# Centering folded into a TensorE product, and a recurrence run two steps further ahead, in a four-layer fp32 kernel

## The edit

The mean of a head's 8 features is no longer taken off by VectorE (a reduction and a subtraction for each half chunk): the products that turn the result to tokens on partitions multiply by a matrix that also takes off the mean, in place of the identity, and ScalarE copies the centred result out of PSUM. The new matrix of 128 x 640 is one more input, loaded behind the RWKV weights. The second of the two products has 256 columns instead of 128.

`AHEAD = 2` puts each step two slots earlier against the pieces of `before` and `after`: the first two steps lie in the last two slots of the pieces that prepare chunk 0, and the last two slots of the loop have none. The wait for the low part of v is split by halves. `after` is reordered: the two halves of the turn are separate pieces. Smaller moves: the first two pieces of RWKV begin one step of the MLP earlier; the split of an attention's last norm is done inside its last unit; behind the loop GpSimd makes the low parts of the next layer's weights before the shift of the mixing, and the bias goes behind the next layer's start.

```diff
 FIRST_PIECES = 2
+FIRST_STEP = CHUNKS * MT - 1 - FIRST_PIECES
+AHEAD = 2
...
 # TensorE
-                    if j == 0:
-                        pe.wait_ge(S["l1_vlo"], KT * (c + 1))
+                    if j % S8 == 0:
+                        pe.wait_ge(S["l1_vlo"], KT * c + j // S8 + 1)
...
                             for k in range(KT):
-                                mm(out[:, k * P:(k + 1) * P], rku[c % 2][:, k, tok], ident, start=(i + k == 0), stop=False,
+                                mm(out[:, k * P:(k + 1) * P], rku[c % 2][:, k, tok], center_f, start=(i + k == 0), stop=False,
                                    skip_group_check=True)
                             for q in range(2):
-                                last = mm(out.rearrange("p (x q j) -> p q j x", q=2, j=4)[:, q], oS[:, q, tok], ident,
-                                          start=False, stop=(i + q == 2), skip_group_check=True)
+                                last = mm(out, oS[:, q, tok], center_s[:, q], start=False, stop=(i + q == 2), skip_group_check=True)
...
                 def after(c, j, among=MIDDLE):
-                    if j == 1:
-                        total(QUADS * c + QUADS - 1)
-                    if j == 3:
-                        tokens_first(c)
+                    if j in (3, 5):
+                        tokens_first(c, j // 2 - 1)
...
                     for j in range(FIRST_PIECES, NS):
+                        if j + 1 >= NS - AHEAD:
+                            vb(j + 1 - NS + AHEAD)
                         before(0, j)
...
-                    vb(0)
                     for n in range(CHUNKS * NS):
                         c, j = divmod(n, NS)
-                        if n + 1 < CHUNKS * NS:
-                            vb(n + 1)
-                        if j in (5, 9, 13):
-                            total(QUADS * c + (j - 5) // 4)
+                        m = n + AHEAD
+                        if m + 1 < CHUNKS * NS:
+                            vb(m + 1)
+                        if m % 4 == 1 and m > 4:
+                            total(m // 4 - 1)
...
 # ScalarE
+                    if j in (4, 6):
+                        h = j // 2 - 2
+                        act.wait_ge(S["l1_og"], 2 * c + h + 1)
+                        if c:
+                            act.wait_ge(S["l1_gn_tp"], KT * c)
+                        A(gn[:, h, :], held(("og", c, h)), ACT.Copy).then_inc(S["l1_cent"], 1)
...
 # VectorE
-                    if piece == 0:
-                        dve.wait_ge(S["l1_og"], 2 * c + h + 1)
-                        if c:
-                            dve.wait_ge(S["l1_gn_tp"], KT * c)
-                        og = held(("og", c, h)).rearrange("p (g j) -> p g j", j=S8)
-                        settle(V.tensor_reduce(gn_sum[:, h, :], og, AX, ALU.add))
-                        V.scalar_tensor_tensor(xg, gn_sum[:, h, :].unsqueeze(2).to_broadcast([P, 64, S8]), -1.0 / S8,
-                                               og, ALU.mult, ALU.add).then_inc(S["l1_cent"], 1)
...
                     for j in range(FIRST_PIECES, NS):
+                        if j == NS - AHEAD:
+                            dve.wait_ge(S["slots_zero"], 8)
+                        if j >= NS - AHEAD:
+                            step(j - NS + AHEAD)
                         before(0, j)
...
                     for n in range(CHUNKS * NS):
                         c, j = divmod(n, NS)
-                        step(n)
+                        if n + AHEAD < CHUNKS * NS:
+                            step(n + AHEAD)
...
 # GpSimd
-                        if n >= 1:
-                            weigh(n - 1)
+                        if n + AHEAD <= CHUNKS * NS:
+                            weigh(n + AHEAD - 1)
...
                     context_parts_lo(0)
+                    weights_lo(0)
+                    weights_lo(1)
                     mixing_shift(2)
                     for n in range(2):
-                        weights_lo(n)
                         value_weights_lo(n)
-                    bias(CHUNKS * L2A)
...
 # the DMA queue, and the host
                 load_weights(sp, s_wl1, wl1, "L1_m1", "L1_W")
+                sp.dma_start(center, t_center).then_inc(s_center, 16)
...
+def centering():
+
+    p, f = np.arange(P), np.arange(D)
+    parts = [np.eye(P) - (p[:, None] // S8 == p[None, :] // S8) / S8]
+    for q in range(2):
+        same = p[:, None] % 32 == f[None, :] // S8
+        parts.append(same * ((4 * q + p[:, None] // 32 == f[None, :] % S8) - 1.0 / S8))
+    return np.concatenate(parts, axis=1).astype(np.float32)
```

More of the change, by code:

```diff
@@ L136, with build @@
 NWRES = _at
-def build(nc, t_x, t_ctx, t_state, t_ltor, t_cross, t_bmask, t_cols, t_rows, t_consts, t_wres, t_mlp,
+def build(nc, t_x, t_ctx, t_state, t_ltor, t_cross, t_bmask, t_cols, t_rows, t_consts, t_center, t_wres, t_mlp,
           t_w2, t_b2, t_wo2, t_out):
@@ L167, in build @@
         rows = view(keep("rows", len(ROWS) * D), "p (r d) -> p r d", d=D)
+        center = at("center", held_to[0] - len(ROWS) * D, P + 2 * D)
+        center_f, center_s = center[:, 0:P], view(center[:, P:], "p (q n) -> p q n", q=2)
         consts_at = held_to[0]
@@ L192, in build @@
         small = keep("small", 16)
-        gn_sum = view(keep("gn_sum", 2 * 64), "p (s g) -> p s g", s=2)
         R = -(-held_to[0] // 8) * 8
@@ L345, in build @@
             sem, ("vectors_in", "w_qkv_in", "w_self_in", "w_cross_in", "w_l1_in", "w_l3_in", "preset", "masks_in", "rows_in", "state_in"))
-        s_ident, s_rows0, s_sel = sem("ident_in"), sem("first_rows_in"), sem("select_in")
+        s_ident, s_rows0, s_sel, s_center = sem("ident_in"), sem("first_rows_in"), sem("select_in"), sem("center_in")
         s_x = [sem(f"x_in{c}") for c in range(CHUNKS)]
@@ L688, in total, with tokens_first @@
                     last.then_inc(S["l1_rs_used"], 1)
-                def tokens_first(c):
+                def tokens_first(c, h):
+                    if c + h == 0:
+                        pe.wait_ge(s_center, 16)
                     pe.wait_ge(S["l1_oS"], 2 * (c + 1))
                     pe.wait_ge(S["l1_uv"], KT * (c + 1))
[L694 to L699, removed]
-                                mm(out[:, k * P:(k + 1) * P], rku[c % 2][:, k, tok], ident, start=(i + k == 0), stop=False,
-                                   skip_group_check=True)
-                            for q in range(2):
-                                last = mm(out.rearrange("p (x q j) -> p q j x", q=2, j=4)[:, q], oS[:, q, tok], ident,
-                                          start=False, stop=(i + q == 2), skip_group_check=True)
-                        last.then_inc(S["l1_og"], 1)
+                    b = take(pe, ("og", c, h), "l1_cent", 2 * c + h + 1, MIDDLE)
+                    for i in range(2):
+                        tok = slice((2 * h + i) * P, (2 * h + i + 1) * P)
+                        out = b[:, i * D:(i + 1) * D]
+                        for k in range(KT):
+                            mm(out[:, k * P:(k + 1) * P], rku[c % 2][:, k, tok], center_f, start=(i + k == 0), stop=False,
+                               skip_group_check=True)
+                        for q in range(2):
+                            last = mm(out, oS[:, q, tok], center_s[:, q], start=False, stop=(i + q == 2), skip_group_check=True)
+                    last.then_inc(S["l1_og"], 1)
                 def mix(c, i):
@@ L846, in rwkv @@
                                 mixing_in(j // 8, 1)
-                            if j in (5, 13):
+                            if j in (7, 13):
                                 mixing_out(j // 8)
@@ L853, in rwkv @@
                         yield 1
-                    after(CHUNKS - 1, 1)
                     after(CHUNKS - 1, 3)
+                    after(CHUNKS - 1, 5)
                     fronts(EARLY)
@@ L1226, in after @@
                     if j in (5, 7):
-                        h = (j - 5) // 2
+                        h = j // 2 - 2
                         act.wait_ge(S["l1_cent"], 2 * c + h + 1)
@@ L1263, in rwkv @@
                     for j in range(FIRST_PIECES, NS):
+                        if j + 1 >= NS - AHEAD:
+                            first_state(j + 1 - NS + AHEAD)
                         before(0, j)
@@ L1269, in rwkv @@
                         yield 1
-                    first_state(0)
                     for n in range(CHUNKS * NS):
                         c, j = divmod(n, NS)
-                        if n + 1 < CHUNKS * NS:
-                            first_state(n + 1)
+                        if n + AHEAD + 1 < CHUNKS * NS:
+                            first_state(n + AHEAD + 1)
                         if c:
@@ L1304, in rwkv @@
                     after(last, 2)
+                    after(last, 4)
+                    after(last, 5)
                     normed(EARLY)
-                    after(last, 5)
+                    after(last, 6)
+                    weights_hi(0)
```

(35 more changed lines are left out.)

## The computation

```python
def step(s, rkvw):
    r_t, k_t, v_t, w_t = rkvw
    a = k_t[..., :, None] * v_t[..., None, :]
    out = jnp.einsum('bhi,bhij->bhj', r_t, u * a + s)
    s = a + w_t[..., :, None] * s
    return (s, out)
_, out = jax.lax.scan(step, s0, rkvw)
og = jnp.moveaxis(out, 0, 1).reshape(b, l, h, s_)
m = og.mean(-1, keepdims=True)
va = ((og - m) ** 2).mean(-1, keepdims=True)
og = ((og - m) / jnp.sqrt(va + 1e-05)).reshape(b, l, e) * gn_w + gn_b
x1 = x + og * g @ Wo.T
xc = _ln(x1, ln2_w, ln2_b)
...
return x1 + rr * (kk @ Wfv.T)
```

## The kernel as it stood

| | |
|---|---|
| median of 3 runs | 1918.36 us (1916.91 to 1918.41) |
| profiled execution, its own time | 1919.72 us |
| its span | 1917.9 us |
| PE busy | 1843.9 us (96%) |
| DVE busy | 1113.1 us (58%) |
| ACT busy | 1045.6 us (55%) |
| POOL busy | 1000.1 us (52%) |

### Profiler output for the unedited kernel

The page is one execution under the profiler, slowest core; times in us unless marked ns, Lnnn a source line. Parts: engine busy times, 40 slices in busy tenths (PEclk is TensorE's granted clock), DMA queues, the critical chain, the costliest instruction groups (busy, mean ns, idle before and its releaser), DMA issues.

```text
span 1917.9 us, 37676 instructions
## 1 busy us (share of the span) xinstructions
PE 1843.9 (96%) x14304; PEld 1498.2 (78%) x14304; DVE 1113.1 (58%) x2100; ACT 1045.6 (55%) x1949; POOL 1000.1 (52%) x1140
## 2 busy tenths in 40 slices
PE   7999999989986999999999999999999999999999
PEld 5777789534454778888888888888888888967798
DVE  4666665489989555454444444445444547756574
ACT  4566553434344656665656656556566565346542
POOL 6777741376654544654544545445445445347530
PEclk9999999989998999999999999999999999999999
DMA  6000010000001222322332333223223310010000
GB/s 242 2 2 2 2 58 1 1 1 1 1 1 50 76 74 91 98 83 83 101 94 83 89 95 94 83 84 110 83 84 94 98 52 23 23 45 2 2 12 34
DMA packets 61841, 108.01 MB, mean 56 GB/s; under 512 B 7008, under 2 KB 42336, under 8 KB 60256
## 3 DMA queue, kind: packets, MB, share of 16 engines
q1 hardware_dynamic: 60784, 103.38, 17.1%
q10 hardware_dynamic: 880, 2.22, 0.3%
HBM read 103.47 MB, written 2.10 MB: 55 GB/s over the span
## 4 chain that ended last, share of the span: by engine, by line
PE 86%; DVE 7%; issue 3%; ACT 2%; POOL 2%; DMA 0%; DVEq 0%; SPq 0%; ACTq 0%; POOLq 0%
PE banks L866 18%; PE banks L937 9%; PE banks L894 9%; PE banks L471 7%; PE banks L629 7%; PE banks L646 7%; PE banks L926 6%; PE banks L907 3%; PE banks L480 3%; PE banks L553 3%; PE banks L539 2%; PE banks L528 2%; PE banks L510 2%; PE banks L465 2%; DVE banks L1690 1%
## 5 line engine op out<-in xcount | busy, mean ns | idle before, releaser
L2026 POOL TENSOR_TENSOR w_lo<-w2ring,w_hi 128x512 fp32r<-128x512 f32 x128 | 180.0, 1406 | 245.0 <-ACT w_hi L1150 245.0
L1843 DVE TENSOR_REDUCE nmax<-banks 128x4 f32<-128x260 f32 x128 | 54.1, 423 | 308.5 <-PE banks L907 308.5
L2109 POOL TENSOR_TENSOR wo_lo<-wo_ring,wo_hi 128x256 fp32r<-128x256 f32 x128 | 93.7, 742 | 238.6 <-ACT wo_hi L1358 238.5
L1831 DVE TENSOR_TENSOR v<-banks,dbv 128x512 f32<-128x512 f32 x128 | 88.5, 691 | 157.6 <-PE banks L894 157.5
L1358 ACT ACTIVATE wo_hi<-wo_ring 128x256 fp32r<-128x256 f32 x128 | 53.0, 417 | 186.2 <-PE banks L937 185.3
L937 PE MATMUL banks<-wo_hi,c_hi 128*128 128x256 f32 x512 | 147.1, 287 | 0.8 <-DVE c_lo L1836 0.8
L937 PE MATMUL banks<-wo_lo,c_hi 128*128 128x256 f32 x512 | 144.7, 283 | 0.0
L937 PE MATMUL banks<-wo_hi,c_lo 128*128 128x256 f32 x512 | 144.6, 282 | 0.0
L1345 ACT ACTIVATE k<-banks,cols 128x512 f32<-128x512 f32 x128 | 88.2, 689 | 80.4 <-PE banks L866 80.4
L926 PE MATMUL banks<-PT,v 128*128 128x128 f32 x1024 | 124.7, 275 | 1.0 <-issue 0.8
L926 PEld LDWEIGHTS banks<-PT,v 128*128 128x128 f32 x1024 | 119.8, 192 | 1.7 <-issue 1.2
(11 more groups left out here) (236 smaller groups left out, 5418.0 us busy)
## 6 DMA issues: line engine op xcount, KB each, us to landing
w2ring<-in_w SPq DMA_DIRECT2D x128, 384.0 KB, 3.2
b2ring<-in_b SPq DMA_DIRECT2D x128, 128.0 KB, 4.0
wo_ring<-in_wo SPq DMA_DIRECT2D x128, 128.0 KB, 3.1
mlp_w<-in_mlp SPq DMA_DIRECT2D x6, 1024.0 KB, 7.5
wl<-in_wres SPq DMA_DIRECT2D x1, 2688.0 KB, 8.7
X<-in_x_in SPq DMA_DIRECT2D x4, 512.0 KB, 11.5
wb<-in_wres SPq DMA_DIRECT2D x2, 1024.0 KB, 10.8
ctxT<-in_ctx_in SPq DMA_DIRECT2D x4, 512.0 KB, 18.8
```

The lines of the kernel that those rows point to most:

```text
L1831: V.tensor_tensor(v2[i], held(("v2", v, i)).rearrange("p (s d) -> p s d", s=HV), dbv, ALU.add).then_inc(S["l2_v"], 1)
L2026: G.tensor_tensor(w2_lo[:, n % 2, :], w2ring[:, n % HR, 0:2 * KT * P], w2_hi[:, n % 2, :].bitcast(f32), ALU.subtract).then_inc(S["l2_wlo"], 1)
L2109: G.tensor_tensor(wo_lo[:, n % 2, :], wo_ring[:, n % WR, :], wo_hi[:, n % 2, :].bitcast(f32), ALU.subtract).then_inc(S["l2_wolo"], 1)
```

## Forecast, written ahead of the run

The prediction took VectorE to bound the kernel where the change acts, the recurrence loop, and TensorE behind it. Gains of 7, 2 and 4 us summed to 13 us, giving 1905 us, between 1896 and 1915.

## Timing with the edit

New time over old: 0.996, so close to no change.

| | before | after |
|---|---|---|
| median | 1918.37 us (1915.57 to 1920.17, 14 runs) | 1911.35 us (1903.86 to 1915.51, 14 runs) |
| ratio | | 0.996 (0.9949 to 0.9971) |
| profiled execution, its own time | 1919.72 us | 1903.94 us |
| its span | 1917.9 us | 1902.1 us |
| mean granted clock of TensorE, profiled | 0.986 | 0.992 |

The brackets of the ratio are its 95% interval. The kernel is 7 us faster. The profiled execution of after is nearly the fastest of its runs; others with a mean clock of 0.987 took 1909.5 to 1913.7 us of span.

What follows compares the result with a forecast made beforehand.

Steps and rivals of the forecast that it cites:

- So VectorE's instructions there are paid nearly in full: Recurrence loop: VectorE, busy 157.70 of 170 us, is the bound, so work taken from it shortens the time almost fully.
- 7 us in the loop: Six of eight half-chunk pairs of reduction and subtraction leave VectorE: 8.1 us, counted as 7 because VectorE also waits.
- Eight copies on ScalarE: Added work, called small: ScalarE is less than half busy; no time was set against the gain.
- double columns: Added work in one set of TensorE's products, called small; no time was set against the gain.
- The two steps taken out of the full loop, 2 us: Two steps move to the stretch before the loop, where VectorE has 7.5 of 28 us free: about 2 us.
- The end of the layer, 4 us: Behind the recurrence: earlier sums and GpSimd splitting weights sooner cut TensorE's 4.71 us wait before the next layer: 4 us.
- The strongest way to the other side: Recurrence: steps stall on GpSimd's late low half of v, 4 us per chunk, 16 us, about 1925 us; slower 0.09.
- the stated range: Whole kernel's time: between 1896 and 1915 us, around 1905 us.
- the 13 us foreseen in and behind the recurrence: Sum of the gains: 7 us in the loop, 2 us for the steps, 4 us at the layer's end.

## Afterwards

### Why the time came out at 1911 us, and which steps of the prediction missed

The main cause of the measured gain is a small line of the diff that the prediction left out of its sum. The split of the last norm of an attention, 4.25 us of VectorE's work, stood behind the attention; TensorE's first product of the MLP that follows waited 3.1 us for it, at the end of the second attention and again at the end of the last one. Moved inside the last unit it runs while TensorE still has work. With only this move the kernel took 1910.79 instead of 1917.88 us (7.1 us less), and with all of the change but this move 1918.2 us, a ratio of 1.0001 (0.9993 to 1.001). In the traces the two ends give 4.0 and 3.9 us.

The steps of the prediction:

- **"So VectorE's instructions there are paid nearly in full", 7 us in the loop.** This step failed. VectorE's busy time did fall (157.70 to 150.25 us of 170), but in the loop TensorE is as full: before, over two chunks of 108.5 us, TensorE was busy 101.39 and VectorE 101.35 us. TensorE waited only 7.0 us there, 3.2 of them for VectorE itself, so there was little to win back. With the centring alone two chunks took 106.0 us: 2.5 of VectorE's 4.9 us were paid, part of them by a better clock (in the chunk where the clock was 1.00 in both, 1.0 of 2.4 us).
- **"Eight copies on ScalarE" and "double columns" are small.** The columns were not: they were put at nothing, and TensorE's product of the new centring took 12.3 instead of 7.3 us in the loop (380 instead of 275 ns for each of its records), on an engine that was 93% busy. The copies are short (0.6 us each), but not in the right place. Alone, the centring made the kernel 5.8 us slower (1923.7 us): the 2.5 us of the loop were lost again in the last chunk and behind the loop, where ScalarE's copies stand ahead of the next layer's weights, and 2.9 us more came at a lower clock near the end, which was not explained.
- **The two steps taken out of the full loop, 2 us.** No run shows this gain. With the steps in their old slots, and all else of the change, the median was 1905.2 us, 4.7 to 6.1 us less than the 1909.9 and 1911.4 us of the kernel after. At a clock of 1.00 two chunks take 105.95 us without and 109.00 us with the steps ahead, and TensorE's waits in them grow from 3.0 to 6.8 us. Over the whole recurrence the traces show a cost of 0.2 to 3.0 us. The rest of the difference goes with the granted clock (0.991 to 0.992 without the steps ahead, 0.990 or less in 17 of 19 runs with them). Whether the order of the steps lowers the clock was not shown; the two runs with the steps ahead that had 0.992 took 1903.9 us, as little as any kernel here.
- **The end of the layer, 4 us.** The mechanism was there: TensorE's wait for the low weights fell from 4.71 to 1.18 us. But the term was too large: from the last sum over heads to the first product of the next layer 12.05 us became 10.33, 1.7 us less. And of the lead at that product 3.4 us were gone inside the next layer (12.51 us there, 9.15 us at 749 us).
- **The strongest way to the other side: a step that waits for the low half of v.** It happened, 2.5 us in one of the two chunks and not 4 us in each of four. Whether it is what the steps ahead cost was tried: with the first half of that part made one piece sooner the wait was gone, others came in its place, and the time was 1911.75 us. Which crossing of steps and pieces costs the 3 us in two chunks stays open.

The time lies inside the stated range and the direction is right, but by luck: the 13 us foreseen in and behind the recurrence came to nothing as a whole, and 7 us came from two places that the prediction did not look at. The diff had them, and the list of TensorE's waits over the whole span of before has `h_lo_a` in second place:

```profile
PE banks L675 <- DVE stS L1694: 12.8, 9, 4.4
PE banks L646 <- DVE h_lo_a L1500: 6.2, 2, 3.1
```

"Nothing as a whole" hides two parts. With the steps in their old slots and the rest of the change the kernel took 1905.2 us, with the split alone 1910.8: the centring, the earlier first pieces and the new orders gave 5.6 us together, and the steps ahead took as much away.

Not tried by themselves: the first pieces of RWKV one MLP step earlier (2.2 us of lead in the traces, at 353 us) and the new order of weights and bias behind the loop. The centring alone gave 1923.7 us and the centring with these and the split 1905.2 us, 18.5 us apart, of which the split alone gave 7.1. The other 11.4 us were not divided, and the clock has a part in them: it was 0.983 to 0.986 in the first and 0.991 to 0.992 in the second.

The clock has a part in the sizes. Around a pause of TensorE the granted clock was lower: 0.93 of full speed over the 25 us around each of the two stalls, and 1.00 without them. Full speed is 2.4 GHz and the lower level 1.2 GHz. By "TensorE: Matmul & The Clock Gate" of the Trainium skill, Part 1, the throttled state is the default and activity releases it. The pairs of windows here agree with that, 0.93 with the stall and 1.00 without. That 3.1 us of waiting, twice, gave 7.1 us and not 6.2 is in line with it; the two were not separated.

### What to carry to other kernels

Read every hunk of a diff against the list of waits of the engine that is busiest over the whole span; a small move that takes away a named wait of a few microseconds there is worth more than a large one that relieves an engine inside a loop. Where two engines are both over 90% busy in a loop, expect to be paid for only part of the work taken from one (here at most half): about the time for which the other waits for it and for what hangs on it, less what the other gets to do in addition. Issuing a chain earlier among other pieces can bring new waits (here 3.0 us became 6.8 in two chunks). Put what the next stage needs first inside the last unit of this stage, not behind it.

### What the runs showed of the hardware

The same program took from 1903.86 to 1915.51 us in 14 runs, with mean granted clocks of 0.992 down to 0.987; the kernel without the steps ahead stayed within 1904.89 to 1906.61 us at 0.991 to 0.992. The clock granted differed in stretches where no instruction did, also between two traces of the same program: 0.94 or 1.00 over 60 us of the last attention, worth 2.9 us. In differences under 0.5% the clock of both runs has to be read beside the time.
